# Loops written out in an MLP and an expert stage, and list padding issued from two engines

## The chip, the cores and the metric

The kernel runs on one core of a Trainium2 chip. The metric is the device time of one execution in microseconds (us), as the median of several runs. Engines are called PE (matmuls; PEld is its weight load), DVE (vector), ACT (scalar), POOL (GpSimd) and SP (the one that only issues transfers here). An engine name with a q (POOLq) is that engine's own sequencer, which issues transfers, branches and waits.

## The reference

The input is 16 images of 32 x 32 tokens with 128 channels, 16384 tokens in all. Three layers follow one another, each with its normalisations:

```python
x = _L0_conv_ref(x, ...)                 # window attention (8x8 windows, 16 heads), then an MLP:
#   x = x + _ln(attention(x));  h = gelu(x @ fc1_w.T + fc1_b);  m = h @ fc2_w.T + fc2_b;  x + _ln(m)
t = _to_tokens(x)
t = t + _L1_attn_ref(_ln_t(t), ...)      # a decayed mix over the sequence, then a relu MLP
t = t + _L1_ffn_ref(_ln_t(t), ...)       # mixture of 8 experts, every token goes to its best two:
#   topv, topi = top_k(softmax(xt @ Wg), 2);  topv = topv / (sum(topv) + 1e-6)
#   for e in range(8):
#       h = gelu(xt @ W1[e] + b1[e]);  out = out + (h @ W2[e] + b2[e]) * scores[:, e:e+1]
```

## The kernel before

The tokens are 128 tiles of 128. The program has a set-up and four stages. Every engine has its own program for each stage, in which a function `step` names the parts of several units in flight at different lags (`TURN`, `FC1`, `FC2` are lags 0, 1, 2 in the last stage), and a driver calls it: `run_all` writes all steps out with constant counts; `run_steps` writes `depth` steps out, runs a loop with `unroll` steps in its body and counts kept in registers, and writes the rest out; `run_families` does so twice in a row. Between engines there are semaphores alone: a `wait` before the work and a `then_inc` behind it. `freed` waits until a buffer that is reused has been read.

- **Attention stage** (to about 696 us): loops over tiles; nothing in it is touched.
- **MLP stage** (lines 844 to 1004, about 696 to 935 us): 32 chunks of 512 tokens. PE turns a chunk (four transposes, line 887), multiplies by the first weight matrix in three passes of split operands (high and low part, four blocks of 512 columns), and by the second. PE, ACT, DVE and POOL call `run_steps` with depth 8 and two chunks a round, lines 910, 932, 977 and 1004.
- **Stage B** (to about 1401 us): the second layer and the routing, all of it `run_all`. POOL scatters each token's row into two of 16 lists, one for each expert and pick, kept in memory (line 1462, eight scatters a chunk, 256 in all). DVE then works out the tables of the expert stage and counts its steps in `r_step`; the first step gives `pad_row`, the end of each list. From there SP (lines 1081 to 1085) writes 256 rows of padding behind each list: in a loop, for each of the 16 lists, a value load of the row and one DMA from `c_pads`. SP waits for all 16 to land. A block ends when every engine has drained (line 1069), and the next stage starts on all of them together.
- **Expert stage** (about 1402 us to the end): 142 units of 256 list rows, 71 for the best picks (family one) and 71 for the second picks (family two). For each unit SP loads the rows (`rowsin`, eight buffers), PE turns them (two transposes, line 1518), DVE writes the row numbers `ids` (line 1578), the low part of the expert's first weights (`c_w_lo`, line 1581) and splits the turned rows into `x_hi` and `x_lo` (lines 1583 to 1587), ACT copies the high part of the weights (line 1553), PE multiplies in three passes (lines 1528 to 1530), ACT applies gelu (line 1560), PE multiplies by the second weights (line 1538), and DVE scales the result (`c_yw`, 16 buffers). Which expert a unit has is loaded from a table into a register at run time (`expert_of`, line 1493). POOL then scatters the unit's two halves to the output: family one with a plain indirect DMA (line 1628), family two with one that reads, adds and writes (line 1630). Before the first scatter of family two POOL waits until every scatter of family one has landed. All five engines call `run_families` with 16 steps a round and 18 written out ahead: steps 0 to 17 straight, 18 to 65 as a loop of three rounds, 66 to 72 straight, 73 to 136 as a loop of four rounds, 137 to 143 straight.

The two lines that decide how many rounds there are:

```python
rounds = (units - depth) // unroll        # run_steps
rounds = (last - first) // unroll         # steady(), in run_families
```

Of the kernel before, what the change touches and what calls it, by code (L numbers as in the profile page):

```python
# [42 lines left out]
CHUNKS = TILES // CHUNK  # L43
CT = CHUNK * P
EXPERTS = 8
# [3 lines left out]
PADS = UROWS  # L49
# [6 lines left out]
FAMILY = PADROW + EXPERTS * PADS  # L56
# [159 lines left out]
def run_families(eng, unroll, depth, reach, step):  # L216


    def known(s):
        return lambda lag: Unit(unroll, None, s - lag) if 0 <= s - lag < UNITS else None  # L220

    def steady(first, last):
        rounds = (last - first) // unroll
        with eng.Fori(0, rounds) as i:
            for k in range(unroll):
                step(lambda lag: Unit(unroll, i, first + k - lag))
        return first + rounds * unroll

    for s in range(depth):
        step(known(s))  # L230
    done = steady(depth, FAM_UNITS)
    for s in range(done, FAM_UNITS + reach):
        step(known(s))
    done = steady(FAM_UNITS + reach, UNITS)
    for s in range(done, UNITS + reach):
        step(known(s))
# [18 lines left out]
def hybrid_kernel(nc, x, qkv_w, q_bias, v_bias, logit_scale, cpb_w1, cpb_b1, cpb_w2, proj_w, proj_b,  # L255
# [4 lines left out]
    with ctx:  # L260
# [588 lines left out]
        with ExitStack() as tmp:  # L849
# [21 lines left out]
            with nc.Block() as block:  # L871
# [8 lines left out]
                @block.tensor  # L880
                def _(pe):
                    def step(at):
                        if t := at(TURN):
                            wait(pe, s["x_in_ready"], t.count(1, 1))
                            freed(pe, s["xT_ready"], t, 1)
                            for j in range(CHUNK):
                                mm = nc.tensor.transpose(b_x[:, P * j:P * j + P], x_in[t.slot(2)][:, j, :], ident)
                            mm.then_inc(s["x_turned"], 1)
                        if t := at(FC1):
                            a = t.slot(2)  # L890
                            wait(pe, s["w_split"], 2)
                            wait(pe, s["x_split"], t.count(1, 1))
                            for f in range(FB):
                                wait(pe, s["h_ready"], t.count(FB, f + 1 - FB))
                                block_of = slice(P * f, P * f + P)
                                nc.tensor.matmul(fc1_banks[f], w_hi[:, block_of], x_hi[a][:, :], start=True, stop=False)
                                nc.tensor.matmul(fc1_banks[f], w_hi[:, block_of], x_lo[a][:, :], start=False, stop=False)
                                nc.tensor.matmul(fc1_banks[f], w_lo[:, block_of], x_hi[a][:, :],
                                                 start=False, stop=True).then_inc(s["fc1_done"], 1)
                        if t := at(FC2):  # L900
                            a = t.slot(2)
                            wait(pe, s["h_ready"], t.count(FB, FB))
                            freed(pe, s["m_ready"], t, 2)
                            for j in range(CHUNK):
                                for f in range(FB):
                                    mm = nc.tensor.matmul(b_y[a][:, P * j:P * j + P], hT[a][:, f, P * j:P * j + P],
                                                          wT[:, FC2_B + f, :], start=(f == 0), stop=(f == FB - 1))
                            mm.then_inc(s["fc2_done"], 1)

                    run_steps(pe, CHUNKS, UNROLL, DEPTH, step)  # L910

                @block.scalar
                def _(act):
                    act.preload_act_table_set("gelu_and_others")

                    def step(at):
                        if t := at(COPY):
                            freed(act, s["x_turned"], t, 2)
                            nc.scalar.activation(flat(x_in[t.slot(2)][:, :, :]), flat(xres[:, bass.ds(t.count(CHUNK), CHUNK), :]),
                                                 ACT.Copy).then_inc(s["x_in_ready"], 1)  # L920
                        if t := at(TURN):
                            wait(act, s["x_turned"], t.count(1, 1))
                            freed(act, s["x_split"], t, 2)
                            nc.scalar.activation(xT[t.slot(2)][:, :], b_x[:, :], ACT.Copy).then_inc(s["xT_ready"], 1)
                        if t := at(FC1):
                            freed(act, s["fc2_done"], t, 2)
                            for f in range(FB):
                                wait(act, s["fc1_done"], t.count(FB, f + 1))
                                nc.scalar.activation(hT[t.slot(2)][:, f, :], fc1_banks[f], ACT.Gelu,
                                                     bias=cols["fc1_b"][0][:, f:f + 1]).then_inc(s["h_ready"], 1)  # L930

                    run_steps(act, CHUNKS, UNROLL, DEPTH, step)

                @block.vector
                def _(dve):
# [38 lines left out]
                                                               ALU.subtract, ALU.mult)  # L974
                            last.then_inc(s["mhat_ready"], 1)

                    run_steps(dve, CHUNKS, UNROLL, DEPTH, step)

                @block.gpsimd
                def _(pool):  # L980
                    for old in spent:
                        pool.sem_clear(old)

                    def step(at):
                        if t := at(POW):
                            a = t.slot(2)
                            wait(pool, s["var_ready"], t.count(1, 1))
                            nc.gpsimd.tensor_tensor(rstd[a][:, :], var[a][:, :], half_col[:, :], ALU.pow).then_inc(s["rstd_ready"], 1)
                        if t := at(RES):
                            a, b = t.slot(2), t.count(1, 1)  # L990
                            here = xres[:, bass.ds(t.count(CHUNK), CHUNK), :]

                            def every(name):
                                return rows[name][0][:, :].rearrange("p (o c) -> p o c", o=1).to_broadcast([P, CHUNK, P])

                            freed(pool, s["x_done"], t, 2, alone=True)
                            nc.gpsimd.tensor_tensor(xb[a][:, :, :], here, every("norm2_b"), ALU.add).then_inc(s["xb_ready"], 1)
                            wait(pool, s["mhat_ready"], b)
                            nc.gpsimd.tensor_tensor(mg[a][:, :, :], m_hat[a][:, :, :], every("norm2_g"), ALU.mult).then_inc(s["mg_ready"], 1)
                            wait(pool, s["xb_ready"], b, alone=True)  # L1000
                            wait(pool, s["mg_ready"], b)
                            nc.gpsimd.tensor_tensor(here, mg[a][:, :, :], xb[a][:, :, :], ALU.add).then_inc(s["x_done"], 1)

                    run_steps(pool, CHUNKS, UNROLL, DEPTH, step)


        early_sems.close()
# [5 lines left out]
        with ExitStack() as tmp:  # L1013
# [52 lines left out]
            def here(t):  # L1066
                return xres[:, bass.ds(t.count(CHUNK), CHUNK), :]

            with nc.Block() as block:
                @block.sync  # L1070
                def _(sp):

                    sp.dma_start(b2_all[:, :], B2.rearrange("e c -> (e c)").partition_broadcast(P)).then_inc(experts_loaded, 16)
                    sp.wait_ge(s["v_ready"], 2 * W_TILES // CHUNK)
                    for half in range(2):
                        of = slice(EXPERTS // 2 * half, EXPERTS // 2 * half + EXPERTS // 2)
                        sp.dma_start(w1_raw[:, of, :], W1[of, :, :].rearrange("e c f -> c e f")).then_inc(experts_loaded, 16)
                        sp.dma_start(w2_all[:, FB * of.start:FB * of.stop, :],
                                     W2[of, :, :].rearrange("e (f p) c -> p (e f) c", p=P)).then_inc(experts_loaded, 16)

                    sp.wait_ge(r_step, 1)
                    for family in range(2):
                        with sp.Fori(0, EXPERTS) as e:
                            first = sp.value_load(pad_row[0:1, bass.ds(e + EXPERTS * family, 1)], min_val=0, max_val=2 * FAMILY - PADS)
                            sp.dma_start(lists[bass.ds(first, PADS), :], c_pads[bass.ds(e * PADS, PADS), :]).then_inc(pads, 16)
                    sp.wait_ge(pads, 16 * LISTS)

                @block.tensor
# [79 lines left out]
                def _(act):  # L1168
# [87 lines left out]
                                                 ACT.Copy).then_inc(s["v_ready"], 1)  # L1256

                    run_all(CHUNKS, DEPTH, step)

                @block.vector  # L1260
                def _(dve):
# [399 lines left out]
```

## Time and profile before

| | |
|---|---|
| median of 3 runs | 1951.62 us (1950.95 to 1953.09) |
| the profiled execution's own time | 1959.61 us |
| its span, first to last instruction | 1956.9 us |
| PE busy | 1759.9 us (90%) |
| DVE busy | 1490.2 us (76%) |
| ACT busy | 1348.5 us (69%) |
| POOL busy | 1335.9 us (68%) |
| mean granted TensorE clock | 0.944 |

Shares of busy time are means over stages with different limits, so they say little of what a change in one stage is worth. In the tables of waits and in timelines, "issue" is time in which the engine waited for nothing that the profile shows. The page's chain of work that ended last holds only POOL's line 1630 in this run, with 0% of the span, so the stages have to be read one by one.

### The profile page before, as it was taken

The numbers are of one execution on the slowest core, as the hardware profiler recorded it, in microseconds if no ns is written. First come the engines' busy times: TensorE is split into PE (matmuls) and PEld (weight loads), VectorE is DVE, ScalarE is ACT, GpSimd is POOL, SyncE is SP. The second block draws the span as 40 slices with busy tenths as digits, with TensorE's granted clock in tenths as the row PEclk, the third lists the DMA queues.
The fourth block names the chain that finished last, engine by engine and source line by source line (L and its number), as shares of the span: only waits on it lengthen the run. The fifth ranks groups of instructions, "written<-read, shape, count | busy, mean of one in ns | idle before, by whom it ended". The sixth has DMA issues, their size and how long they took to land. (4 is left out here: it accounts for less than half of the span.)

```text
span 1956.9 us, 60973 instructions
## 1 busy us (share of the span) xinstructions
PE 1759.9 (90%) x17447; PEld 1424.0 (73%) x17448; DVE 1490.2 (76%) x5372; ACT 1348.5 (69%) x3191; POOL 1335.9 (68%) x1723
## 2 busy tenths in 40 slices
PE   1999999999999989998599999996299999999993
PEld 1577777777677669997366666664299889999993
DVE  4588888888888859998589999996277767766672
ACT  0488888888888855553498888884276667666661
POOL 2488888888888837778126666667455445788887
PEclk7599999999999979999699999997599999999997
DMA  2000000000000020000001132111322222455553
GB/s 68 14 16 13 13 13 13 13 13 14 14 14 13 5 88 1 0 0 0 11 17 46 46 98 79 46 46 58 87 77 74 69 67 75 75 74 74 75 71 32
DMA packets 84852, 79.45 MB, mean 41 GB/s; under 512 B 15722, under 2 KB 75314, under 8 KB 84370
## 3 DMA queue, kind: packets, MB, share of 16 engines
q0 software_dynamic: 33184, 35.95, 9.2%
q1 hardware_dynamic: 48828, 40.23, 7.2%
q10 hardware_dynamic: 2678, 1.49, 0.3%
q8 instruction: 55, 0.90, 0.2%
q14 instruction: 107, 0.88, 0.1%
HBM read 41.64 MB, written 42.40 MB: 43 GB/s over the span
## 5 line engine op out<-in xcount | busy, mean ns | idle before, releaser
L1462 POOL DMA_INDIRECT lists<-b_listed,b_slots x256 | 258.1, 1008 | 200.3 <-DVE b_slots L1340 130.7
L1630 POOL DMA_INDIRECT out_dram<-c_yw,c_ids x142 | 223.4, 1573 | 44.2 <-issue 36.3
L1628 POOL DMA_INDIRECT out_dram<-c_yw,c_ids x142 | 138.2, 973 | 150.2 <-DVE c_yw L1602 128.0
L1560 ACT ACTIVATE c_hT<-s_bank,b_all 128x256 f32<-128x256 f32 x284 | 120.2, 471 | 147.5 <-PE s_bank L1530 145.4
L832 POOL TENSOR_TENSOR qm<-qkT,qmask 128x256 f32<-128x256 f32 x256 | 161.1, 629 | 31.0 <-ACT qkT L720 31.0
L796 DVE TENSOR_TENSOR prob<-s_bank,bias_tab 128x1024 f32<-128x1024 f32 x128 | 155.4, 1214 | 0.8 <-PE s_bank L655 0.8
L686 PE MATMUL s_bank<-qm,km 64*128 64x256 f32 x1024 | 149.5, 412 | 0.0
L739 ACT ACTIVATE root<-s_bank 128x1024 bf16<-128x1024 f32 x128 | 131.2, 1025 | 23.0 <-PE s_bank L686 16.2
L626 PE MATMUL bank<-vx,prob 128*64 128x18 f32 x4096 | 144.9, 214 | 0.0
L626 PEld LDWEIGHTS bank<-vx,prob 128*64 128x64 f32 x4096 | 132.1, 140 | 16.4 <-issue 1.7
L816 POOL TENSOR_SCALAR o_hat<-o_p,mv,rstd 128x128 f32<-128x128 f32 x128 | 101.7, 795 | 55.9 <-ACT rstd L711 55.8
L1093 PE MATMUL s_bank<-b_xT,wT 128*128 128x512 f32 x256 | 133.2, 624 | 7.2 <-ACT b_xT L1200 2.7
L1538 PE MATMUL bank<-xres,c_hT 128*128 x1136 | 139.5, 276 | 0.0
L1538 PE MATMUL s_bank<-xres,c_hT 128*128 x1136 | 138.9, 275 | 0.1
L700 ACT ACTIVATE prob<-prob 128x1024 f32<-128x1024 f32 x128 | 134.2, 1049 | 0.7 <-DVE prob L796 0.7
L1538 PEld LDWEIGHTS bank<-xres,c_hT 128*128 128x128 f32 x1136 | 134.3, 193 | 0.0
L1538 PEld LDWEIGHTS s_bank<-xres,c_hT 128*128 128x128 f32 x1136 | 133.4, 192 | 0.3 <-issue 0.3
L834 POOL TENSOR_TENSOR km<-qkT,pack 128x128 f32<-128x128 f32 x256 | 125.9, 492 | 0.0
L1156 PE MATMUL bank<-wT,b_hT 128*128 128x128 f32 x1024 | 122.8, 278 | 0.5 <-ACT b_hT L1185 0.5
L1156 PEld LDWEIGHTS bank<-wT,b_hT 128*128 128x128 f32 x1024 | 116.7, 192 | 7.9 <-issue 6.8
L1560 ACT ACTIVATE c_hT<-bank,b_all 128x256 f32<-128x256 f32 x284 | 119.8, 478 | 0.8 <-PE bank L1530 0.7
L1553 ACT ACTIVATE c_w_hi<-xres 128x512 fp32r x142 | 89.7, 632 | 33.9 <-issue 18.0
(259 smaller groups left out, 5287.4 us busy)
## 6 DMA issues: line engine op xcount, KB each, us to landing
c_rowsin<-lists SPq DMA_DIRECT2D x142, 132.0 KB
out_dram<-c_yw,c_ids POOLq DMA_INDIRECT x284
lists<-b_listed,b_slots POOLq DMA_INDIRECT x256, 2.3
x_in<-in_x_dram SPq DMA_DIRECT2D x48, 64.0 KB
x_in<-in_x_dram SPq DMA_DIRECT2D x48, 48.0 KB
lists<-in_c_pads_dram SPq DMA_DIRECT2D x2, 1056.0 KB, 7.2
lists<-in_c_pads_dram SPq DMA_DIRECT2D x16, 132.0 KB, 2.5
out_dram<-in_c_pads_dram SPq DMA_DIRECT2D x1, 2048.0 KB, 15.3
```

The source lines that it names most:

```text
L626: mm = nc.tensor.matmul(b_pv[NWIN * w:NWIN * w + NWIN, VB * j:VB * j + VB], prob[t.slot(4)][:, lo:lo + NWIN], vx[t.slot(8)][:, w, j, :], s ...
L686: mm = nc.tensor.matmul(scores[t.slot(2)][:, 512 * r + 256 * w:512 * r + 256 * w + 256], km[t.slot(2)][half, w, :, :].rearrange("p h m -> ...
L700: nc.scalar.activation(prob[t.slot(4)][:, :], prob[t.slot(4)][:, :], ACT.Exp).then_inc(s["p_ready"], 1)
L796: nc.vector.tensor_tensor(prob[t.slot(4)][:, :], scores[t.slot(2)][:, :], bias_tab[:, kind, :], ALU.add).then_inc(s["sb_ready"], 1)
L832: nc.gpsimd.tensor_tensor(qm[a][:, w, :, :], qkT[a][:, NWIN * w:NWIN * w + NWIN].rearrange("p (o n) -> p o n", o=1).to_broadcast([P, 4, NW ...
L1093: nc.tensor.matmul(b_h[f % 2], wT[:, W1_B + f, :], xT[t.slot(2)][:, :], start=True, stop=True).then_inc(s["fc1_done"], 1)
L1156: mm = nc.tensor.matmul(b_f[:, P * j:P * j + P], hT[a][:, f, P * j:P * j + P], wT[:, W2_B + f, :], start=False, stop=(j == CHUNK - 1 and f ...
L1462: pool.indirect_dma_start(lists, bass.IndirectOffsetOnAxis(ap=slots[t.slot(4)][:, 2 * j + k:2 * j + k + 1], axis=0), listed[t.slot(4)][:, ...
L1538: mm = nc.tensor.matmul(b_y[a][:, P * j:P * j + P], hT[a][:, f, P * j:P * j + P], w2_all[:, bass.ds(e * FB + f, 1), :].rearrange("p o c -> ...
L1560: nc.scalar.activation(hT[a][:, f, :], b_h[f], ACT.Gelu, bias=b1_all[:, bass.ds(e * FB + f, 1)]).then_inc(s["h_ready"], 1)
L1628: pool.indirect_dma_start(out, target, yw[t.slot(YW)][:, j, :], None).then_inc(added[t.slot(4)], 16)
L1630: pool.indirect_dma_start(out, target, yw[t.slot(YW)][:, j, :], None, compute_op=ALU.add).then_inc(added[t.slot(4)], 16)
```

## The change

Three edits. The four engines of the MLP stage call `run_all` in the place of `run_steps`. `run_families` writes out all 73 steps of family one (18 to 65 were a loop); family two keeps its loop, and POOL's and the other engines' work in a unit is the same as before. The padding is a function `pad_lists` with constant list numbers; SP calls it for the eight lists of family one, ACT for the eight of family two, behind its last step of stage B and a wait for `r_step`. SP still waits for all 16 landings.

```diff
--- before.py
+++ after.py
@@ -226,10 +226,7 @@
                 step(lambda lag: Unit(unroll, i, first + k - lag))
         return first + rounds * unroll
 
-    for s in range(depth):
-        step(known(s))
-    done = steady(depth, FAM_UNITS)
-    for s in range(done, FAM_UNITS + reach):
+    for s in range(FAM_UNITS + reach):
         step(known(s))
     done = steady(FAM_UNITS + reach, UNITS)
     for s in range(done, UNITS + reach):
@@ -907,7 +904,7 @@
                                                           wT[:, FC2_B + f, :], start=(f == 0), stop=(f == FB - 1))
                             mm.then_inc(s["fc2_done"], 1)
 
-                    run_steps(pe, CHUNKS, UNROLL, DEPTH, step)
+                    run_all(CHUNKS, DEPTH, step)
 
                 @block.scalar
                 def _(act):
@@ -929,7 +926,7 @@
                                 nc.scalar.activation(hT[t.slot(2)][:, f, :], fc1_banks[f], ACT.Gelu,
                                                      bias=cols["fc1_b"][0][:, f:f + 1]).then_inc(s["h_ready"], 1)
 
-                    run_steps(act, CHUNKS, UNROLL, DEPTH, step)
+                    run_all(CHUNKS, DEPTH, step)
 
                 @block.vector
                 def _(dve):
@@ -974,7 +971,7 @@
                                                                ALU.subtract, ALU.mult)
                             last.then_inc(s["mhat_ready"], 1)
 
-                    run_steps(dve, CHUNKS, UNROLL, DEPTH, step)
+                    run_all(CHUNKS, DEPTH, step)
 
                 @block.gpsimd
                 def _(pool):
@@ -1001,7 +998,7 @@
                             wait(pool, s["mg_ready"], b)
                             nc.gpsimd.tensor_tensor(here, mg[a][:, :, :], xb[a][:, :, :], ALU.add).then_inc(s["x_done"], 1)
 
-                    run_steps(pool, CHUNKS, UNROLL, DEPTH, step)
+                    run_all(CHUNKS, DEPTH, step)
 
 
         early_sems.close()
@@ -1066,6 +1063,13 @@
             def here(t):
                 return xres[:, bass.ds(t.count(CHUNK), CHUNK), :]
 
+            def pad_lists(eng, family):
+
+                for e in range(EXPERTS):
+                    of = EXPERTS * family + e
+                    first = eng.value_load(pad_row[0:1, of:of + 1], min_val=0, max_val=2 * FAMILY - PADS)
+                    eng.dma_start(lists[bass.ds(first, PADS), :], c_pads[PADS * e:PADS * e + PADS, :]).then_inc(pads, 16)
+
             with nc.Block() as block:
                 @block.sync
                 def _(sp):
@@ -1079,10 +1083,7 @@
                                      W2[of, :, :].rearrange("e (f p) c -> p (e f) c", p=P)).then_inc(experts_loaded, 16)
 
                     sp.wait_ge(r_step, 1)
-                    for family in range(2):
-                        with sp.Fori(0, EXPERTS) as e:
-                            first = sp.value_load(pad_row[0:1, bass.ds(e + EXPERTS * family, 1)], min_val=0, max_val=2 * FAMILY - PADS)
-                            sp.dma_start(lists[bass.ds(first, PADS), :], c_pads[bass.ds(e * PADS, PADS), :]).then_inc(pads, 16)
+                    pad_lists(sp, 0)
                     sp.wait_ge(pads, 16 * LISTS)
 
                 @block.tensor
@@ -1256,6 +1257,9 @@
                                                  ACT.Copy).then_inc(s["v_ready"], 1)
 
                     run_all(CHUNKS, DEPTH, step)
+
+                    act.wait_ge(r_step, 1)
+                    pad_lists(act, 1)
 
                 @block.vector
                 def _(dve):
```

## Rows read from the trace of the kernel before

Times in timelines and windows are us from the span's start.

**Rows 1.** Page part 5: line engine op out<-in xcount | busy, mean ns | idle before, releaser.
```profile
L1630 POOL DMA_INDIRECT out_dram<-c_yw,c_ids x142 | 223.4, 1573 | 44.2 <-issue 36.3
```

**Rows 2.** Timeline of POOL: start us, us, engine, instruction [idle before, releaser].
```profile
1681.34 0.95 POOL L1628 DMA_INDIRECT out_dram<-c_yw,c_ids  x1 [0.30 <-issue]
1683.51 1.72 POOL L1630 DMA_INDIRECT out_dram<-c_yw,c_ids  x1 [1.22 <-DVE c_yw L1607]
...
1948.34 1.55 POOL L1630 DMA_INDIRECT out_dram<-c_yw,c_ids  x1 [0.30 <-issue]
```

**Rows 3.** Windows, line 1518 alone: us, PE busy (x), PEld (x), PEclk, DMA share, GB/s.
```profile
1414.15:1463.88 49.73, 5.34 (x28) 3.54 (x29) 1.00 0.25 75
1467.32:1652.30 184.98, 18.32 (x96) 12.15 (x97) 0.99 0.23 71
1652.30:1666.66 14.36, 1.53 (x8) 1.01 (x9) 1.00 0.25 76
```

**Rows 4.** PE's waits in 1467:1653, then 1414:1464: us in total, times, longest.
```profile
PE s_bank L1528 <- DVE c_x_lo L1587: 9.5, 12, 3.4
...
PE s_bank L1528 <- issue: 0.2, 1, 0.2
```

**Rows 5.** Windows, line 887 alone (straight chunks, then the loop's).
```profile
713.33:754.01 40.68, 3.60 (x25) 2.83 (x25) 1.00 0.00 1
754.01:899.12 145.11, 12.61 (x85) 9.89 (x86) 1.00 0.00 0
```

**Rows 6.** Timeline of PE at the two branches back of family one's loop.
```profile
1533.65 0.38 PE L1528 MATMUL s_bank<-c_x_hi,c_w_hi 128*128 128x256 f32 x1 [3.23 <-DVE c_x_lo L1587]
...
1595.97 0.38 PE L1528 MATMUL s_bank<-c_x_hi,c_w_hi 128*128 128x256 f32 x1 [3.42 <-DVE c_x_lo L1587]
```

**Rows 7.** Timeline of DVE at the first of them.
```profile
1531.03 0.32 DVE L1578 CAST c_ids<-c_rowsin 128x2 uint32<-128x2 f32 x1 [2.65 <-issue]
```

**Rows 8.** Windows: us, busy (x) of PE, PEld, DVE, ACT, POOL, PEclk, DMA, GB/s.
```profile
1414.15:1463.88 49.73, 49.45 (x422) 48.34 (x421) 39.16 (x126) 34.67 (x84) 26.35 (x27) 1.00 0.25 75
1530.04:1536.97 6.93, 3.70 (x32) 3.47 (x31) 4.38 (x14) 4.75 (x12) 1.99 (x3) 1.00 0.15 48
1592.16:1600.86 8.70, 5.28 (x32) 5.05 (x31) 4.30 (x14) 5.07 (x12) 2.94 (x4) 0.80 0.14 43
```

**Rows 9.** Groups of DVE (columns as in 1) in 1467.32:1652.30, then 1414.15:1463.88.
```profile
L1581 DVE CAST c_w_lo<-xres 128x512 fp32r x48 | 20.6, 428 | 22.4 <-PE bank L1530 21.0 <-issue 1.5
...
L1581 DVE CAST c_w_lo<-xres 128x512 fp32r x14 | 6.0, 432 | 2.4 <-PE bank L1530 1.2 <-issue 0.5
```

**Rows 10.** Queues in 1414:1464, then 1467:1653: packets, MB, share of 16 engines.
```profile
q8 instruction: 4, 0.07, 0.5%
q14 instruction: 6, 0.05, 0.3%
...
q14 instruction: 27, 0.22, 0.4%
q8 instruction: 5, 0.08, 0.2%
```

**Rows 11.** Timelines of SP and of POOL at the end of stage B.
```profile
1365.66 26.83 SPq L1085 DMA_DIRECT2D lists<-in_c_pads_dram  x16
...
1392.96 0.96 POOL L1462 DMA_INDIRECT lists<-b_listed,b_slots  x1 [0.30 <-issue]
```

**Rows 12.** Lines 1069 and 1495 (block ends): ns min/median/max, first and last start.
```profile
L1069 ACTq DRAIN  x1: 259/259/259, 1361.5 to 1361.5; - x1
...
L1069 SPq DRAIN  x1: 13/13/13, 1394.9 to 1394.9; - x1
...
L1069 POOLq DRAIN  x1: 5292/5292/5292, 1395.5 to 1395.5; - x1
...
L1495 POOLq DRAIN  x1: 4951/4951/4951, 1951.8 to 1951.8; - x1
```

## The prediction, as it was made

> **What bounds the kernel now.** I read from the end backwards, since the chain of waits holds only the last two DMAs. First the page's group of POOL's read-modify-write scatters (line 1630): 142 of them, and nearly all of the idle time before them is "issue", POOL's own hand-over [rows 1]. In the timeline they follow one another from 1683.51 to the last one at 1948.34, every 264.83 / 141 = 1.88 us on the mean [rows 2]. So the second expert family (units 71 to 141) is POOL's queue from start to end: (1948.34 + 1.55 - 1683.51) = 266.4 us, whatever PE, DVE or ACT do meanwhile. The reader should see two things in that: nothing that only speeds up family two could move the end, and everything that brings POOL's first scatter at 1683.51 forward moves the end by the same amount. That scatter is ended by a wait for DVE (1.22 us <-DVE c_yw) right behind the last plain scatter at 1681.34 [rows 2], so it follows family one.
>
> Second, what is family one (units 0 to 70) bounded by? Each unit has two transposes at line 1518, so the stretches between them are counted in units [rows 3]. Straight code, units 3 to 16: 49.73 us for 14 units, 3.55 each. The loop, units 18 to 65: 184.98 us for 48 units, 3.85 each. Straight code again, units 66 to 69: 14.36 us for 4 units, 3.59 each. The instructions of a unit are the same in all three; the form of the program is what differs. The waits of PE name the place: in the loop PE waited 9.5 us in 12 waits on DVE's c_x_lo, in the straight stretch only once, 0.2 us [rows 4].
>
> Third, the MLP stage (lines 880 to 1004). Four transposes at line 887 mark a chunk; PE's matmuls follow one another without a gap, and the chunk takes 6.78 us in straight code (40.68 us for 6) and 145.11 / 21 = 6.91 us in the loop [rows 5], whose round holds two chunks and a branch.
>
> **The change part by part.**
>
> MLP written out. run_steps with depth 8 and two chunks a round makes (32 - 8) // 2 = 12 rounds; all become straight. PE is the bound in both forms, so the straight pace should hold: 21 chunks by (6.91 - 6.78) = 2.7 us. The branch and counter instructions of ACT, DVE and POOL that vanish too lie beside PE's work and count for nothing; if PE were not the bound, one of them would be late next, and the straight chunks of the same stage show that it isn't. Bounds: 2.4 if only 18 chunks gain, 2.8 with the last one.
>
> Family one written out. The loop has 53 // 16 = 3 rounds, so two branches back. Each shows as one long unit, 6.93 and 8.70 us from its transposes to the next unit's [rows 8], with PE waiting 3.23 and 3.42 us for DVE's c_x_lo [rows 6]. On DVE the first instruction after the branch comes after 2.65 us of idle time that nothing in the profile ends ("issue") [rows 7]: the code at the head of the loop has to be there again first. Over the second one the granted clock is 0.80, against 1.00 over the first and in straight code [rows 8], part of the time at 1.2 instead of 2.4 GHz after PE stood still; that is why 8.70 exceeds 6.93. Both go: 6.93 + 8.70 - 2 x 3.57 = 8.5 us. The other 46 units of the loop take (184.98 - 15.63) / 46 = 3.68 us. Here it is register arithmetic: with counters in registers DVE stood 22.4 us before its 48 c_w_lo, 0.47 each, and 2.4 us before 14 in the straight stretch, 0.17 each [rows 9], and c_w_lo leads to c_x_lo, for which PE waits. The value load of the expert stays, and units from 16 on also wait for an earlier scatter, as units 66 to 69 do and units 3 to 16 don't; between 3.55 and 3.59 I take 3.57. So 46 x (3.68 - 3.57) = 5.1 us, and for the family 184.98 - 48 x 3.57 = 13.6 us. Bounds: 14.6 at 3.55, 12.7 at 3.59, 8.3 if the pace stays at 3.68 and the two branches alone go. What is late next is PE itself: in the straight stretch it was busy for 49.45 of 49.73 us [rows 8]. POOL's plain scatters last 0.96 us twice a unit and have room. All 13.6 us pass to POOL's first scatter of family two.
>
> More code to bring in. The straight stretch of 50 us took 4 instruction packets on q8 and 6 on q14; the loop's 186 us took 5 and 27 [rows 10]. Written out, 171 us at the straight stretch's rate are 14 and 21: q14 has fewer than now, q8 has 9 more. In the straight stretch PE had one such wait of 0.2 us [rows 4]; cost 0, at most 0.2 for each of the 14 pages, 2.8 us.
>
> Padding by two queues. SP's 16 copies run from 1365.66 for 26.83 us, 1.68 us each, and POOL's list scatters go on beside them to 1393.92 [rows 11]. SP is through at 1394.9; POOL comes to its drain at 1395.5 and needs 5.29 us for it [rows 12], so the stage ends by POOL, and the 4.95 us of its drain at the kernel's end [rows 12] say that this pause isn't SP's doing. With eight copies on SP and eight on ACT, which is idle from 1361.5 [rows 12], both are through near 1380. ACT's eight value loads, issues and landings hide behind POOL's scatters; only were these 13 us shorter would they show. POOL's scatters keep their 1.26 us with the copies beside them, so I count 0, with 0.3 us either way. The Trainium skill (DMA: Bandwidth & Descriptors, "Issuing engines are not separate DMA queues") says that starting DMAs from several engines saves only the time to issue them; by it half of SP's stretch, 13.4 us, would be saved were SP the bound, and with it the forecast would be 1922. The 0.6 us between SP's drain and POOL's say that it can't be.
>
> **Sum.** 2.7 + 13.6 + 0 = 16.3 us. The profiled execution took 1959.61 us with a span of 1956.9; it becomes 1943.3 and 1940.6. The median of the runs shown is 1951.62, 8.0 us below the profiled one, and I subtract the same from it: 1935.3 us.
>
> **The rivals.**
>
> A. The branches go and the pace stays: 2.7 + 8.3 = 11.0 us, 1940.6. For it: units 66 to 69 are few, and the last of the straight stretches is the slower one. Against it: c_w_lo's idle time.
>
> B. The stalls are partly the trace's own. The untraced runs are 8.0 us shorter; were all of that in family one's loop, the gain would be 8.3 us, 1943.3. For it: a missing page is a DMA like any other, and records are written beside it. Against it: the 8.0 us can as well lie in the other loops or in the 142 scatters of family two, a pace that the change leaves alone.
>
> C. Nothing is gained that reaches POOL: its first scatter of family two waits for the landing of all earlier ones, and if that came later than the row shows, what is won would be waited away: 1951.6 - 2.7 = 1948.9, no change. Against it: the wait is 1.22 us and named DVE.
>
> D. Slower: PE's pages are missing. Written out, PE loses a loop body that stayed at hand and needs 14 pages on q8 while rows and scatters keep the DMA engines 25% busy. If each came as late as the page at the branch (2.65 us on DVE, the nearest row), that is 14 x 2.65 = 37.1 us and 1951.6 - 16.3 + 37.1 = 1972.4. It decides from the seventh late page on (16.3 / 2.65 = 6.2). Against it: four such pages came in the straight stretch with one wait of 0.2 us.
>
> E. The padding was on the path after all, by a wait that the rows don't show: half of the 26.83 us more, 13.4, so 1922. Against it: POOL's drain comes 0.6 us behind SP's.
>
> **How the numbers follow.** Forecast 0.66, A 0.13, B 0.08, C 0.07, D 0.05, E 0.01. The likeliest gives 1935.3. The sum's own bounds are 8.3 + 2.4 = 10.7 and 14.6 + 2.8 + 0.3 = 17.7, that is 1933.9 to 1940.9. The range goes on to B's 1943.3 and down by as much as the untraced runs may differ the other way, about 4 us: 1930.5 to 1944; it leaves C, D and E out, 0.13. A measurement of this kernel can tell about 0.2%, 3.9 us, from no change: faster 0.66 + 0.13 + 0.08 + 0.01 = 0.88, same 0.07, slower 0.05.
>
> **What would show it.** Right: 6.78 us for every MLP chunk; no unit of family one longer than 5 us; 3.5 to 3.6 us a unit from 18 to 65; granted clock 1.00 there; POOL's first scatter of line 1630 16 us earlier and its rate unchanged; POOL's drain at the end of stage B where it was, less 2.7 us. Wrong: an "issue" wait on PE or DVE above 1 us in family one's straight code (D), units still at 3.65 or more (A), or the first read-modify-write scatter that waits for a DMA (C).

## The result, and the profile after

The changed kernel takes 1939.08 us (median of 4 runs, 1936.22 to 1941.96) against 1952.36 us for the kernel before in the same comparison. The ratio is 0.9921, 95% interval 0.9900 to 0.9943: by this ratio 15.4 us are gained where 16.3 had been forecast. The two medians lie 13.3 us apart, and 1939.08 is 3.8 us above the forecast of 1935.3, inside the range of 1930.5 to 1944. The profiled execution took 1936.36 us, span 1934.2. The lines moved: 1069 is now 1073, 1518 is 1522, 1581 is 1585, 1592 is 1596, 1628 and 1630 are 1632 and 1634.

Windows over the MLP stage, line 884 alone (columns as in [rows 5]):

```profile
705.56:746.24 40.68, 3.60 (x24) 2.83 (x25) 1.00 0.01 1
746.24:888.62 142.38, 12.59 (x84) 9.89 (x85) 1.00 0.00 1
```

The first stretch is [rows 5]'s to the hundredth; the second, 21 chunks, is 142.38 us where it was 145.11. That is 2.7 us, 6.78 a chunk everywhere.

Windows over family one, line 1522 alone: units 3 to 16, 18 to 65, 66 to 69, as in [rows 3].

```profile
1403.18:1452.88 49.70, 5.34 (x28) 3.54 (x29) 1.00 0.25 73
1456.44:1629.35 172.91, 18.33 (x96) 12.14 (x97) 1.00 0.26 76
1629.35:1643.60 14.25, 1.53 (x9) 1.02 (x10) 1.00 0.27 79
```

Units 18 to 65 fell from 184.98 to 172.91 us, 12.1 less, at a granted clock of 1.00 throughout. The waits of PE in the second stretch answer to [rows 4], where the first line read 9.5, 12, 3.4:

```profile
PE s_bank L1532 <- DVE c_x_lo L1591: 1.0, 3, 0.5
PE s_bank L1532 <- issue: 0.4, 2, 0.2
```

Timeline of POOL, and the page's group of its read-modify-write scatters, which answer to [rows 2] and [rows 1]:

```profile
1658.41 0.96 POOL L1632 DMA_INDIRECT out_dram<-c_yw,c_ids  x1 [0.30 <-issue]
1660.58 1.71 POOL L1634 DMA_INDIRECT out_dram<-c_yw,c_ids  x1 [1.21 <-DVE c_yw L1611]
...
1925.28 1.55 POOL L1634 DMA_INDIRECT out_dram<-c_yw,c_ids  x1 [0.30 <-issue]
```

```profile
L1634 POOL DMA_INDIRECT out_dram<-c_yw,c_ids x142 | 223.3, 1572 | 44.2 <-issue 36.3
```

The first one comes 22.9 us earlier, and from the first to the last it is 264.7 us, before 264.8: family two is the same queue, started sooner. Of these 22.9 us only 2.7 and 12.1 belong to the change. Another 7.8 lie in the attention stage, which the diff doesn't touch. A window over its first tiles, the kernel before and then the changed one (us, busy of PE, PEld, DVE, ACT, POOL, PEclk, DMA share, GB/s):

```profile
60.00:100.00 40.00, 38.56 (x397) 25.23 (x395) 22.95 (x59) 23.00 (x53) 17.34 (x35) 0.65 0.04 12
```

```profile
60.00:100.00 40.00, 38.20 (x510) 25.50 (x508) 29.10 (x79) 29.61 (x71) 24.62 (x49) 0.92 0.05 15
```

With the same 38 us of busy time PE did 397 matmuls in the one and 510 in the other: the granted clock was 0.65 and 0.92, so in the one most of the stretch was still at 1.2 GHz. That differs from execution to execution of one kernel: the four of the changed kernel took 1936.36 and 1936.22 us at a mean clock of 0.951, and 1941.8 and 1941.96 at 0.947. In the traces of the nine experiments, whose attention stage is the same code, this stretch had 0.62 to 1.00, and the point at which [rows 5] begin (713.33 there) lay between 704.1 and 715.4 us. So the profiled execution of before, 8 us above the median of its runs, was one with a long start, and a difference of two profiles needs this row before it is read.

Line 1073, the block end after the padding, answers to [rows 12]:

```profile
L1073 SPq DRAIN  x1: 13/13/13, 1367.3 to 1367.3; - x1
L1073 POOLq DRAIN  x1: 5284/5284/5284, 1384.8 to 1384.8; - x1
```

SP now waits 17.5 us for POOL where it was 0.6; POOL's own drain is the same 5.28 us, and starts 10.7 us earlier, of which 7.8 and 2.7 were won ahead of stage B. Instruction packets in 174 us around units 18 to 65 (columns as in [rows 10]):

```profile
q8 instruction: 13, 0.21, 0.5%
q14 instruction: 19, 0.16, 0.3%
```

### The profile page after: what moved, and what is told of

Same layout as the page of the kernel before. It is cut to its first block and busy times, and to the rows that moved or that the text cites. A ratio compares the mean times of both kernels' runs of the same rounds, so it can differ in the third digit from the quotient of the medians.

```text
span 1934.2 us, 59532 instructions
## 1 busy us (share of the span) xinstructions
PE 1745.2 (90%) x17447; PEld 1416.0 (73%) x17448; DVE 1492.5 (77%) x5372; ACT 1342.6 (69%) x3191; POOL 1334.0 (69%) x1723
## 5 line engine op out<-in xcount | busy, mean ns | idle before, releaser
L829 POOL TENSOR_TENSOR qm<-qkT,qmask 128x256 f32<-128x256 f32 x256 | 160.7, 628 | 22.9 <-ACT qkT L717 22.9
```

What stands on the lines that cost most here:

```text
L829: nc.gpsimd.tensor_tensor(qm[a][:, w, :, :], qkT[a][:, NWIN * w:NWIN * w + NWIN].rearrange("p (o n) -> p o n", o=1).to_broadcast([P, 4, NW ...
```

## The experiments

Each kernel is timed against the kernel before on the same chip.

**Family one alone.** The edit of `run_families` from the diff, nothing else.

```diff
-    for s in range(depth):
-        step(known(s))
-    done = steady(depth, FAM_UNITS)
-    for s in range(done, FAM_UNITS + reach):
+    for s in range(FAM_UNITS + reach):
         step(known(s))
```

> Only the first expert family is written out. Theory: units 18 to 65 take 173 us (3.60 each) where they took 185, no unit over 5 us, POOL's first read-modify-write scatter follows 12 us earlier after the start of the stage, its rate stays at 1.88 us, and the time falls by 12 us, ratio 0.9938. Rival (the stalls at the branches are partly the profiler's own): the profile shows the 12 us, the time falls by 4 to 8 us only, ratio 0.996 to 0.998. Rival (the scatters' landing is waited for instead): first read-modify-write scatter with a wait for a DMA, no change, ratio 1.000.

Ratio 0.9944 (0.9920 to 0.9968), 1940.83 us against 1953.42. Window over units 18 to 65, line of the transposes:

```profile
1467.85:1639.83 171.98, 18.34 (x96) 12.14 (x97) 1.00 0.26 76
```

13.0 us in the trace, 10.9 us in the time (by the ratio), with an interval of 6.2 to 15.6. The stalls are not the profiler's own, as far as this interval can say, and nothing waits in their place.

**One round.** The loops of the expert stage get a body of 48 steps.

```diff
-            DEPTH, UNROLL = YW + 2, YW
+            DEPTH, UNROLL = YW + 2, 3 * YW
```

> The expert stage's loops get a body of 48 steps and so one round each: units 18 to 65 have their counts in registers as before, but no branch back is taken. It tells the two terms of the family apart. Theory (8.5 us the two branches, 5.1 us the register arithmetic): units 18 to 65 take 185.0 - 8.5 = 176.5 us, no unit over 5 us, c_w_lo on DVE still idles some 0.4 us ahead of each, and the time falls by 8.5 us, ratio 0.9956. Rival (the whole gain is the branches): 173 us as with everything written out, ratio 0.994. Rival (long straight code has page stalls of its own): a unit of 5 us or more in 18 to 65, over 180 us.

Ratio 0.9933 (0.9907 to 0.9959); units 18 to 65 take 171.96 us, as with everything written out. But the experiment doesn't tell the two terms apart. Line 1493, the value load of the expert, on DVE, first in the kernel before, then here (count, ns):

```profile
L1493 DVEq FUSED_REGOPS  x410: 53/190/214, 1404.5 to 1922.9; - x137
```

```profile
L1493 DVEq FUSED_REGOPS  x284: 190/190/210, 1406.7 to 1908.9; - x142
```

The register instructions of 53 ns are gone: a loop of one round was built as straight code. It is a second run of family one alone, with family two's loop gone as well. What separates the terms are 14 units of the first round, 20 to 33, ahead of any branch (line of the transposes; before, then the changed kernel):

```profile
1475.02:1526.60 51.58, 5.34 (x28) 3.54 (x29) 1.00 0.24 75
```

```profile
1464.06:1514.44 50.38, 5.34 (x29) 3.54 (x30) 1.00 0.26 76
```

3.68 and 3.60 a unit with no branch between them, so counts in registers cost 0.09 us a unit. Which engine's register instructions hold the unit isn't shown by this.

**The MLP alone.** The same line on PE, ACT, DVE and POOL:

```diff
-                    run_steps(pe, CHUNKS, UNROLL, DEPTH, step)
+                    run_all(CHUNKS, DEPTH, step)
```

> Only the MLP stage is written out. Theory (each edit gives its own stage's gain and nothing else): every chunk takes 6.78 us, the stage from its first to its last group of transposes takes 204.6 us where it took 207.5, so about 2.9 us less in all, ratio 0.9985; the expert stage keeps its two long units (6.9 and 8.7 us). Rival (writing the MLP out also shortens the attention stage ahead of it, which was 7.8 us shorter in the changed kernel's profile): the attention stage from first to last transpose takes 612.6 us and not 621.5 in every profile of this form, and the time falls by about 10.7 us, ratio 0.9945.

Ratio 1.0009 (0.9993 to 1.0026): no gain. The MLP's 21 chunks took 142.38 us, 2.7 less, as in the changed kernel. The loss is in family one, which the edit doesn't touch. Timeline of DVE behind the first branch back, the window over units 18 to 65, and the windows of the two long units (the last column but two is PEclk):

```profile
1525.21 0.33 DVE L1578 CAST c_ids<-c_rowsin 128x2 uint32<-128x2 f32 x1 [2.63 <-issue]
1528.18 0.43 DVE L1581 CAST c_w_lo<-xres 128x512 fp32r x1 [2.63 <-issue]
```

```profile
1461.68:1652.24 190.56, 18.32 (x97) 12.14 (x97) 0.96 0.23 69
...
1524.58:1535.72 11.14, 6.26 (x32) 6.04 (x31) 4.49 (x14) 5.99 (x13) 2.87 (x3) 0.69 0.12 38
1590.32:1601.21 10.89, 5.70 (x33) 5.47 (x32) 4.50 (x14) 5.94 (x13) 2.93 (x4) 0.69 0.13 42
```

In the kernel before DVE stood still once, for 2.65 us [rows 7]; here a second pause of 2.63 us follows one instruction later (0.81 is what the loop shows there without it, in the next experiment), the two units take 22.0 us in the place of 15.6 [rows 8], and units 18 to 65 take 5.6 us more. -2.7 + 5.6 = 2.9 us longer, and the interval of the ratio, 1.4 us shorter to 5.1 longer, holds it.

**The MLP on all engines but DVE, and on DVE alone.** That line on PE, ACT and POOL; then on DVE only:

```diff
-                    run_steps(dve, CHUNKS, UNROLL, DEPTH, step)
+                    run_all(CHUNKS, DEPTH, step)
```

> The MLP stage is written out on PE, ACT and POOL; DVE keeps its loop there, so DVE's program of the expert stage lies where it lay in the kernel before. Theory (what the kernel with the MLP alone written out lost at the family's two branches, two units of 11.14 and 10.89 us in the place of 6.93 and 8.70, comes from where DVE's loop body lies: there its first page ends behind one instruction and a second has to come): the two units are 6.9 to 9.7 us again, without the second pause of DVE (1.78 us behind c_ids), chunks of the MLP take 6.78 us, and the time falls by 2 to 3 us, ratio 0.9985 to 0.999. Rival (ACT's place, or chance): the two units stay near 11 us with DVE's second pause, ratio 1.000 to 1.002.

> In the MLP stage DVE's program alone is written out. Theory (the place of DVE's loop body): DVE pauses twice at each branch back in family one, 2.4 us and 1.8 us, and the two units take some 11 us each; the MLP's chunks keep 6.91 us on the mean, since PE's loop is what made them longer; time 2 to 6 us longer, ratio 1.001 to 1.003. Rival: units of 7 to 9 us and no change.

Ratios 0.9989 (0.9970 to 1.0009) and 1.0010 (0.9989 to 1.0030): too near each other for the times, but not for the traces. With DVE's loop kept: DVE behind the branch, the 21 chunks of the MLP (line 887), units 18 to 65 (line 1518).

```profile
1522.26 0.17 DVE L1578 CAST c_ids<-c_rowsin 128x2 uint32<-128x2 f32 x1 [2.81 <-issue]
1523.23 0.43 DVE L1581 CAST c_w_lo<-xres 128x512 fp32r x1 [0.81 <-issue]
```

```profile
747.74:891.02 143.28, 12.60 (x84) 9.89 (x85) 1.00 0.00 1
...
1458.58:1645.90 187.32, 18.33 (x96) 12.18 (x97) 0.97 0.23 70
```

With DVE alone written out:

```profile
1520.64 0.31 DVE L1578 CAST c_ids<-c_rowsin 128x2 uint32<-128x2 f32 x1 [2.65 <-issue]
1523.60 0.43 DVE L1581 CAST c_w_lo<-xres 128x512 fp32r x1 [2.65 <-issue]
```

```profile
746.68:889.06 142.38, 12.61 (x85) 9.89 (x86) 1.00 0.00 0
...
1456.97:1648.18 191.21, 18.33 (x96) 12.18 (x97) 0.96 0.23 69
```

Two things follow. The second pause goes with DVE's program and not with the others': it is there when only DVE's part of the MLP is written out, and away when all others are. The family's code is the same in all of them; what differs for DVE is how much of its program lies ahead of it. That the place of the loop's head sets the price of a branch back is therefore likely, but argued: no run moved the head by itself. And the MLP's long chunks were mainly DVE's: its loop alone written out gives the whole 2.7 us (142.38), while the other three without it give 1.8 (143.28). The trace of the kernel before has the place. PE's first pass, which reads DVE's split chunk, starts 0.59 us behind the transposes in every second chunk and 0.35 in the others:

```profile
767.79 0.60 PE L887 MATMUL s_bank<-pack,m_x_in 128*128 128x128 f32 x4
768.38 0.49 PE L896 MATMUL s_bank<-m_x_hi,m_w_hi 128*128 128x512 f32 x1
...
774.82 0.60 PE L887 MATMUL s_bank<-pack,m_x_in 128*128 128x128 f32 x4
775.17 0.48 PE L896 MATMUL s_bank<-m_x_hi,m_w_hi 128*128 128x512 f32 x1
```

With DVE's loop kept it is 0.46 and 0.36, in the changed kernel 0.36 in every chunk. Both expectations had the MLP the other way round.

**The padding alone.** `pad_lists` and its two calls, as in the change:

```diff
-                    for family in range(2):
-                        with sp.Fori(0, EXPERTS) as e:
...
+                    pad_lists(sp, 0)
...
+                    act.wait_ge(r_step, 1)
+                    pad_lists(act, 1)
```

> Only the padding is split between SP and ACT. Theory: the 16 copies are through some 13 us earlier, POOL's last list scatter and its drain of 5.3 us stay where they are, and the time is the same within 0.3 us, ratio 1.000. Rival (the padding is on the path by a wait that the rows do not show): the expert stage starts up to 13.4 us earlier, ratio 0.993.

Ratio 0.9990 (0.9974 to 1.0006). SP's copies and the block's end:

```profile
1355.96 9.76 SPq L1074 DMA_DIRECT2D lists<-in_c_pads_dram  x8
```

```profile
L1076 POOLq DRAIN  x1: 5292/5292/5292, 1386.2 to 1386.2; - x1
```

SP's eight copies take 9.8 us and ACT's eight, beside them, 9.6, where the sixteen took 26.8. SP is then at its drain at 1368.7 and waits for POOL, whose drain is the same 5.29 us as in [rows 12]. By these rows the edit is worth nothing here, and no change lies within the interval.

This run's expert stage is the code of the kernel before, so it also shows how far one trace of the same loop lies from another. Units 18 to 65 (the transposes), then the two long units:

```profile
1457.55:1644.96 187.41, 18.33 (x97) 12.25 (x97) 0.97 0.24 70
...
1520.29:1528.88 8.59, 5.31 (x33) 5.08 (x32) 4.42 (x14) 5.42 (x13) 2.94 (x4) 0.80 0.14 47
1583.84:1593.52 9.68, 6.50 (x32) 6.27 (x31) 4.50 (x14) 5.54 (x13) 2.93 (x4) 0.65 0.15 45
```

With one pause of DVE at each branch, as before (2.69 and 2.61 us), the two units take 18.3 us, as with DVE's MLP loop kept, and not 15.6: the granted clock over the first is 0.80 where [rows 8] had 1.00. So the loop's 184.98 us in the trace of before is the shortest of three, and a gain or loss measured from it alone is uncertain by some 2.4 us.

**Both families.** The changed kernel, `run_families` with no loop at all:

```diff
-    for s in range(FAM_UNITS + reach):
+    for s in range(UNITS + reach):
         step(known(s))
-    done = steady(FAM_UNITS + reach, UNITS)
-    for s in range(done, UNITS + reach):
-        step(known(s))
```

> The changed kernel with family two written out as well. Theory (family two is POOL's queue): from POOL's first to its last read-modify-write scatter 264 to 266 us as before, and the same time as the changed kernel, ratio 0.992. Rival (PE's or DVE's branches there still count): family two shorter by the price of three branches, some 12 us, ratio 0.986.

Ratio 0.9935 (0.9908 to 0.9962), the changed kernel's within the interval. POOL's first and last read-modify-write scatter:

```profile
1660.88 1.61 POOL L1631 DMA_INDIRECT out_dram<-c_yw,c_ids  x1 [2.12 <-issue]
...
1926.73 1.55 POOL L1631 DMA_INDIRECT out_dram<-c_yw,c_ids  x1 [0.30 <-issue]
```

265.9 us from one to the other, where the changed kernel had 264.7: the loop gone on every engine, and nothing gained. Family two is POOL's.

**DVE one step later.** The changed kernel's units alternate 3.43 and some 3.70 us. Timeline of its DVE over one long unit:

```profile
1470.53 0.42 DVE L1591 TENSOR_TENSOR c_x_lo<-bank,c_x_top 128x256 fp32r<-128x256 f32 x1
1471.51 0.42 DVE L1596 TENSOR_TENSOR c_ys<-bank,b_all 128x256 f32<-128x256 f32 x1 [0.55 <-PE bank L1542]
...
1472.92 0.16 DVE L1582 CAST c_ids<-c_rowsin 128x2 uint32<-128x2 f32 x1
1473.34 0.43 DVE L1585 CAST c_w_lo<-xres 128x512 fp32r x1 [0.26 <-issue]
...
1474.35 0.42 DVE L1591 TENSOR_TENSOR c_x_lo<-s_bank,c_x_top 128x256 fp32r<-128x256 f32 x1
```

c_ys waits for PE's last matmul of a unit, and the next unit's split, which PE needs, is queued behind it. So:

```diff
-                        if t := at(FC2):
+                        if t := at(FC2 + 1):
                             a, b = t.slot(2), t.count(1, 1)
                             e = expert_of(dve, t)
...
-                    run_families(dve, UNROLL, DEPTH, FC2, step)
+                    run_families(dve, UNROLL, DEPTH, FC2 + 1, step)
```

> The changed kernel, with DVE's part behind the second weights (c_ys, c_x_res, c_yw) moved one step later, so that DVE splits unit s before it waits for the result of PE's own step s. Theory (in straight code family one is held by DVE's c_x_lo on every second unit, 3.70 beside 3.43 us, since c_ys waits for PE's last matmul and stands ahead of the next split): all units 3.43 to 3.5 us, units 18 to 65 in 165 to 168 us where the changed kernel takes 172.9, and over the 71 units 7 to 10 us less than the changed kernel, ratio 0.987 to 0.989. Rival (the value loads and the scatters hold it): 3.60 a unit as before, ratio 0.992.

1927.32 us, ratio 0.9851 (0.9822 to 0.9880): it beats both kernels. Windows over units 3 to 16 and 18 to 65, all engines:

```profile
1403.80:1451.87 48.07, 48.07 (x423) 48.07 (x421) 39.73 (x126) 36.89 (x83) 25.39 (x26) 1.00 0.24 74
1455.30:1620.10 164.80, 164.80 (x1442) 164.80 (x1441) 135.91 (x432) 129.22 (x288) 92.49 (x96) 1.00 0.27 80
```

3.43 us a unit, and PE is busy all of the time by the profile. It had been held by the order of DVE's work. POOL's first read-modify-write scatter comes at 1651.86, 8.7 us before the changed kernel's, which fits the 7 to 10 us expected; the two ratios are 13.7 us apart, with intervals of some 4 and 6 us to either side.

**DVE one step later, with the loops.** The same two lines in the kernel before.

> The kernel before, loops and padding as they were, with DVE's c_ys, c_x_res and c_yw one step later. It tells what writing family one out is worth once DVE is out of PE's way. Theory (the register arithmetic counts only because DVE is late for PE; the branches stall DVE whatever its order): units 18 to 65 take 3.43 us each except the two behind the branches, 46 x 3.43 + 2 x 7 to 10 = 172 to 178 us, units 3 to 16 3.43 each, so 8 to 13 us less than the kernel before, ratio 0.9935 to 0.996. Rival (a DVE that is ahead hides the branches too): 165 to 168 us, no unit over 5 us, ratio 0.9895. Rival (register arithmetic still holds the pace): 3.6 to 3.7 a unit, 179 to 183 us, ratio 0.997.

Ratio 0.9951 (0.9935 to 0.9968). Windows over units 3 to 16, 18 to 65, and the two long ones:

```profile
1407.12:1455.20 48.08, 48.08 (x422) 48.08 (x421) 39.42 (x126) 36.91 (x83) 24.98 (x26) 1.00 0.25 74
1458.63:1635.46 176.83, 171.70 (x1442) 169.17 (x1441) 133.81 (x428) 128.85 (x287) 92.34 (x96) 0.98 0.25 73
1518.51:1525.98 7.47, 5.25 (x33) 5.02 (x32) 5.47 (x17) 5.00 (x11) 2.21 (x3) 0.77 0.13 39
1579.02:1586.67 7.65, 5.44 (x33) 5.01 (x32) 5.68 (x19) 5.00 (x11) 2.09 (x3) 0.78 0.16 46
```

The branches still cost 15.1 - 2 x 3.43 = 8.3 us, and the other 46 units take (176.83 - 15.12) / 46 = 3.52, which is 0.08 above 3.43. That is no after-effect of the branches, as units 20 to 33 show, ahead of both (line of the transposes; here, then in the experiment above):

```profile
1465.50:1514.67 49.17, 5.35 (x28) 3.54 (x29) 1.00 0.26 77
```

```profile
1462.17:1510.23 48.06, 5.35 (x28) 3.53 (x29) 1.00 0.28 80
```

3.51 and 3.43 a unit at a clock of 1.00, where the two kernels with the old order of DVE had 3.68 and 3.60. So a DVE that is ahead hides neither the branches nor the registers. The total is inside the 172 to 178 us expected, but the theory's reason, registers that count only because DVE is late, failed. The two edits add up, as far as one trace of each can say: written out, units 18 to 65 lose 12.1 us with the old order (184.98 to 172.91) and 12.0 with the new one (176.83 to 164.80); the new order takes 8.2 us with the loop and 8.1 without.

## Why the prediction was right, and where not

- **Family two is POOL's queue** and passes a gain ahead of it on: shown, by 264.7 us in the changed kernel and by 265.9 with its loops gone.
- **MLP, 2.7 us**: the size was right (145.11 to 142.38), the reason wrong. PE was not "the bound in both forms": in the loop it started the first pass 0.24 us late in every second chunk, and DVE's branches and counters, which were to "count for nothing", were enough, taken away alone, for the whole gain. And the term is no constant of the edit: alone it was given back at family one's branches. That it counted in full here is luck in so far as the prediction didn't ask what more straight code ahead would do to a loop behind it; in this change family one's loop was gone.
- **Family, 13.6 us**: mis-sized, 12.1 measured, below its own bounds of 12.7 to 14.6. The two branches were right in the trace that they were read from (15.63 - 2 x 3.60 = 8.4 for 8.5); from the 18.3 us of the padding's trace it would be 11.1, so 13.6 for the family lies between the two. The register term was 5.1 and came to 46 x (3.68 - 3.60) = 3.7: the straight pace had been taken between two stretches of 3.55 and 3.59, and came out at 3.60, with 3.58 for units 18 to 65 in the run of family one alone. That this term is DVE's arithmetic, as the prediction read it, isn't shown: [rows 9] name PE's line 1530 for 21.0 of the 22.4 us, and with DVE ahead 0.08 us a unit stay. The sentence "what is late next is PE itself" failed too: DVE's c_x_lo stayed late for every second unit, and taking that away as well brought 164.80 us.
- **Code to bring in, 0**: held; 13 packets on q8 and 19 on q14 for the 14 and 21 forecast, and no wait of PE over 0.5 us. Rival D falls. The Trainium skill (Runtime: NRT & Kernel Launch, "Instruction fetch mechanics") says that code is fetched in sequence ahead of its use, mostly hidden, and that a taken branch to code that isn't at hand stops the engine for a fetch. The traces agree as far as they go: no such wait in 172.9 us of straight code, and 2.6 to 2.8 us of DVE behind each branch whose rows stand above; that those are fetches no row shows. The section gives blocks of 16 KiB. A packet is about 16 KB on q8 (0.21 MB / 13) and 8 KB on q14 (0.16 MB / 19); whether a packet is a whole block no run here shows.
- **Padding, 0**: held, ratio 0.9990 alone, though the copies were through in 9.8 us where 13.4 had been worked out. Rival E falls; so does C, since POOL's first scatter of family two waits 1.21 us for DVE, as before.
- **The 8.0 us** between the profiled execution and the median, subtracted as they stood and put into family one's stalls by rival B, lay in the first tiles of the attention stage. Rival A's time of 1940.6 is not far from the measured one, but its mechanism, a pace that stays at 3.68, isn't there.
- By the trace the change is worth 2.7 + 12.1 = 14.8 us, and 2.4 more if the padding's trace is taken for the loop; the time says 15.4, with an interval of 11.1 to 19.5, and can't tell these apart.

## What to carry to other kernels

Where PE waits on a vector engine in every second unit, look first at what is queued ahead of the operand it needs: two lines that moved a later part one step back took units 18 to 65 from 185.0 to 176.8 us with the loop, and from 172.9 to 164.8 without it, two thirds of what writing the loop out brought. A loop's branch back is worth removing on the engines that others wait for, and its price should be read from the kernel as it will be, since writing out code ahead of the loop on the same engine raised it here. And before two profiles are subtracted, lay their stages side by side; a stage that the diff doesn't touch may differ by more than the edit.

## What the runs showed of the hardware

A branch back in family one's loop cost DVE one pause of 2.6 to 2.9 us, or two of 2.6 to 3.0, in the same code; two in both kernels that had DVE's own MLP program written out ahead of that loop. The two units behind the branches took 15.6 us in the kernel before, 18.3 with the padding alone and 18.4 with DVE's MLP loop kept, with one pause each; with two it was 22.0 and 22.9. That the second pause is the wait for one more block of code is likely, but only argued: no run here ties a packet to an address. DVE isn't the only engine that stands still there: with DVE's MLP loop kept, PE's wait of 3.25 us at the second branch was ended by ACT's c_w_hi, ahead of which ACT had stood for 4.29 us ("issue"). So what DVE's branch alone would be worth is open. Part of the longer units is TensorE's clock: after PE had stood still, the granted clock over them was 0.69 to 0.71 with two pauses, 0.65 to 0.80 with one, and in one unit with a single wait of 3.23 us it stayed at 1.00 [rows 6, 8]. Moving sixteen copies onto two engines took the stretch from 26.8 to 9.8 us, more than half off: outside the loop a copy took its engine 1.22 us (9.76 / 8), and in it 1.68; nothing waited for it.
